# Attention inside a four-layer kernel: row maxima written into two rows of the query stacks, the identity product left out

**Profile.** The page is one execution under the profiler, slowest core; times in us unless marked ns, Lnnn a source line. Parts: engine busy times, 40 slices in busy tenths (PEclk is TensorE's granted clock), DMA queues, the critical chain, the costliest instruction groups (busy, mean ns, idle before and its releaser), DMA issues.

```text
span 799.1 us, 13055 instructions
## 1 busy us (share of the span) xinstructions
PE 748.5 (94%) x4503; PEld 554.2 (69%) x4503; DVE 524.5 (66%) x1138; ACT 374.1 (47%) x666; POOL 454.2 (57%) x657
## 2 busy tenths in 40 slices
PE   8999899999989887979998999999999999999995
PEld 7888555555545556858776777777777777688884
DVE  6644677777767449788967786688878655830124
ACT  5311465666666544633432544535354553553412
POOL 4533133444343224753656875967798596885833
PEclk9999699999999999989999999999999999999998
DMA  9005744555470021544674432643354331252301
GB/s 329 4 1 178 218 142 153 182 186 185 157 264 1 2 101 34 174 155 164 216 242 135 136 115 99 175 149 98 121 159 121 103 96 29 65 159 80 96 0 53
DMA packets 57024, 101.38 MB, mean 127 GB/s; under 512 B 13696, under 2 KB 17280, under 8 KB 54784
## 3 DMA queue, kind: packets, MB, share of 16 engines
q1 hardware_dynamic: 53552, 82.14, 33.4%
q0 software_dynamic: 2304, 16.78, 5.8%
q10 hardware_dynamic: 1104, 1.64, 0.8%
HBM read 74.58 MB, written 27.00 MB: 127 GB/s over the span
## 4 chain that ended last, share of the span: by engine, by line
PE 66%; DVE 14%; ACT 8%; POOL 7%; issue 4%; DMA 0%; DVEq 0%; ACTq 0%; POOLq 0%
PE psum L1646 21%; PE psum L1666 13%; PE psum L1489 8%; PE psum L1761 4%; ACT probs L1082 3%; PE psum L1465 3%; PE psum L1750 2%; PE psum L1546 2%; PE psum L1740 2%; DVE negmax L1404 2%; PE psum L1742 2%; POOL wgu_lo L847 2%; PE psum L1697 1%; POOL h_lo L852 1%; PE psum L1689 1%
## 5 line engine op out<-in xcount | busy, mean ns | idle before, releaser
L1646 PE MATMUL psum<-xt_hi,wgu_hi 128*128 128x512 f32 (+1 forms) x352 | 141.4, 402 | 1.4 <-DVE hf L1252 1.4
L1646 PE MATMUL psum<-xt_hi,wgu_lo 128*128 128x512 f32 (+1 forms) x352 | 139.8, 397 | 0.0
L1646 PE MATMUL psum<-xt_lo,wgu_hi 128*128 128x512 f32 (+1 forms) x352 | 139.0, 395 | 0.0
L847 POOL TENSOR_TENSOR wgu_lo<-raw,wgu_hi 128x512 fp32r<-128x512 f32 (+1 forms) x88 | 116.5, 1328 | 23.9 <-ACT wgu_hi L1025 23.1
L1404 DVE TENSOR_REDUCE negmax<-psum 128x2 f32<-128x1024 f32 (+3 forms) x128 | 104.3, 823 | 37.7 <-PE psum L1550 36.5
L895 POOL TENSOR_SCALAR_AFFINE_SELECT probs<-probs 128x256 f32<-128x256 f32 x128 | 52.1, 407 | 120.6 <-ACT probs L1082 120.2
L1082 ACT ACTIVATE probs<-psum 128x1024 f32<-128x1024 f32 (+3 forms) x128 | 89.5, 709 | 50.5 <-PE psum L1750 48.3
L847 POOL TENSOR_TENSOR wd_lo<-raw,wd_hi 128x512 fp32r<-128x512 f32 (+1 forms) x44 | 58.8, 1342 | 45.6 <-ACT wd_hi L1032 45.4
L1025 ACT ACTIVATE wgu_hi<-raw 128x512 fp32r<-128x512 f32 (+1 forms) x88 | 54.4, 619 | 62.6 <-PE psum L1646 33.7
L1252 DVE TENSOR_TENSOR hf<-sg,psum 128x512 f32<-128x512 f32 (+1 forms) x44 | 30.0, 682 | 79.3 <-PE psum L1646 59.7
L1666 PE MATMUL psum<-wd_hi,h_hi 128*128 128x512 f32 (+1 forms) x176 | 73.7, 419 | 4.1 <-POOL h_lo L852 1.9
(11 more groups left out here) (223 smaller groups left out, 1567.2 us busy)
## 6 DMA issues: line engine op xcount, KB each, us to landing
raw<-full SPq DMA_DIRECT2D x60, 256.0 KB, 2.7
raw<-in_gu_t SPq DMA_DIRECT2D x40, 256.0 KB, 2.9
stage_w<-in_w SPq DMA_DIRECT2D x30, 256.0 KB, 2.9
full<-stage_w SPq DMA_DIRECT2D x30, 256.0 KB, 2.8
xt_hi<-turned POOLq DMA_DIRECT2D x7, 1024.0 KB, 5.3
xt_lo<-turned POOLq DMA_DIRECT2D x7, 1024.0 KB, 7.6
turned<-w_hi SPq DMA_DIRECT2D x52, 128.0 KB, 3.2
turned<-w_lo SPq DMA_DIRECT2D x26, 128.0 KB, 2.5
```

The costliest lines, as they stand in the source:

```text
L847: nc.gpsimd.tensor_tensor(lo, src, hi.bitcast(F32), ALU.subtract).then_inc(sem("w_lo"), 1)
L1646: ins = nc.tensor.matmul(bank[q % 3][0:n, :], (wgu_hi, wgu_lo)[hi_w][:, q % 4, k, 0:n], XT[hi_x][:, k, ch * 512:ch * 512 + 512], start=ite ...
```

**Starting point.**

- median of 3 runs: 799.34 us (796.65 to 801.78)
- the profiled execution: time, span: 801.19 us, 799.1 us
- busy over the span: PE 748.5, DVE 524.5, ACT 374.1, POOL 454.2 us
- mean granted TensorE clock: 0.976
- PLACE steps, first and last: 85.9 us and 268.4 us from the start
- chain that ended last: PE 66%, DVE 14%, ACT 8%, POOL 7%

**Task.**

```python
B, S, D = x.shape            # 2, 512, 512
H, HD = 32, 16
q = apply_rotary((layernorm(x) @ wq).reshape(B, S, H, HD))
k = apply_rotary((layernorm(x) @ wk).reshape(B, S, H, HD))
v = (layernorm(x) @ wv).reshape(B, S, H, HD)
scores = einsum('bqhd,bkhd->bhqk', q, k) / sqrt(HD)
scores = where(causal, scores, finfo.min)
out = einsum('bhqk,bkhd->bqhd', softmax(scores, -1), v).reshape(B, S, D) @ wo
x = x + layernorm(out)
```

**Modification.** The identity product is left out. The four transposing products write 66 partitions of the bank, each overwriting it, and ScalarE copies two rows of each head, in two instructions of 2 partitions x 512 columns, straight into the query stack, which TWO then reads. For that the maxima's rows become rows 0 and 1 of each head's 64, so the fixed rows move from the end of the 64 to their beginning. The list of steps is unchanged.

```diff
-        def q_less_max(g):
-            return w_hi[:, 1 + g % 4 // 2, 2 + g % 2, :]
...
-                        row = 64 * h + HD * copy
+                        row = 64 * h + HD * (copy + 1)
...
-                        sp.dma_start(turned[half, j, 64 * h + 3 * HD:64 * h + 64], a["stack_rows"][j]).then_inc(sem("stack_rows_in"), 16)
+                        sp.dma_start(turned[half, j, 64 * h:64 * h + HD], a["stack_rows"][j]).then_inc(sem("stack_rows_in"), 16)
...
                 elif what == PLACE:
                     act.wait_ge(sem("placed"), g + 1)
-                    nc.scalar.activation(q_less_max(g), bank[6][:, :], ACT.Copy).then_inc(sem("q_less_max"), 1)
+                    for h in range(2):
+                        rows = slice(64 * h, 64 * h + 2)
+                        ins = nc.scalar.activation(q_stack(g)[rows, :], bank[6][rows, :], ACT.Copy)
+                    ins.then_inc(sem("q_less_max"), 1)
...
-                        link(nc.vector.tensor_copy(rows[:, :, :, 3 * HD], negmax[:, g, :, :]))
-                        nc.vector.tensor_tensor(rows[:, :, :, 3 * HD + 1], negmax[:, g, :, :], rows[:, :, :, 3 * HD].bitcast(F32),
+                        link(nc.vector.tensor_copy(rows[:, :, :, 0], negmax[:, g, :, :]))
+                        nc.vector.tensor_tensor(rows[:, :, :, 1], negmax[:, g, :, :], rows[:, :, :, 0].bitcast(F32),
                                                 ALU.subtract).then_inc(sem("max_row"), 1)
...
                     places = g + 1
-                    nc.tensor.matmul(bank[6][:, :], ident_r[:, :], q_stack(g), start=True, stop=False)
                     for t in range(TB):
-                        ins = nc.tensor.matmul(bank[6][:, t * P:(t + 1) * P], max_row[:, t, :], ident_r[:, :], start=False, stop=t == TB - 1)
+                        ins = nc.tensor.matmul(bank[6][0:66, t * P:(t + 1) * P], max_row[:, t, 0:66], ident_r[:, :], start=True, stop=True)
                     ins.then_inc(sem("placed"), 1)
...
                         ins = nc.tensor.matmul(pair_of_banks(e)[:, h, 0:(TB - i) * P], k_stack(g)[rows, i * P:(i + 1) * P],
-                                               q_less_max(g)[rows, i * P:S], start=True, stop=True)
+                                               q_stack(g)[rows, i * P:S], start=True, stop=True)
```

**Outcome.** Run time went up by 1.6%.

The kernel became slower: 810.95 us median of 4 runs (807.32 to 816.17) against 798.75 us (796.65 to 801.78) for the kernel before beside it. The ratio is 1.0155, with a 95% interval of 1.0086 to 1.0224.

What follows compares the result with a forecast made beforehand. TensorE and ScalarE were taken to bind each other: 1.8 us more over 16 periods, less 2 to 3 us given back at the first four PLACE steps, sums to about zero. Forecast 799 us, range 792 to 806 us.

Steps and rivals of the forecast that it cites:

- The place of the loss: Between 86 and 270 us TensorE and ScalarE hold each other; a period loses at its second PLACE, 1.8 us over 16 periods.
- ScalarE's gapless stretch: Behind the second PLACE's copies, ScalarE runs without a gap to the exponential at 187.94, so about 0.1 us is lost.
- The product's saving: On TensorE at each PLACE, leaving out the identity product saves 0.34 us, 11 us for 32 times.
- the size of the added copy: On ScalarE at each PLACE, a copy of 2 partitions costs 0.50 us like one of 128, 16 us for 32 times.
- the balance at the second PLACE: Copies start 0.39 us earlier, at 185.89, the exponential at 186.89 instead of 186.78; about 0.1 us is lost.
- At the first PLACE: Products end 0.34 us earlier, but the exponential behind the copies starts later; TensorE keeps only 0.05 us of gain.
- The credit of 2 to 3 us: At the first four PLACE steps, at lower clock, the identity product is longer and TensorE binds; that gives back 2 to 3 us.
- The alternative named: Second PLACE pays the added copy in full: some 0.5 us a period, 8 us, 807 us; slower by over 1%: 0.19.

**Why the prediction was wrong.**

The prediction was 799 us, no change: the identity product's saving and the added copy would cancel. The measured time was 811 us. **The cause is ScalarE's second copy on the chain that TensorE waits for**: with that copy alone left out the kernel took 785.5 us, 14.7 us less than the kernel before. With the identity product kept, two copies of two rows took 832.3 us and one copy of 128 rows 798.6 us. Held each against the kernel before beside it, three steps give the whole: without the product and with one copy, -14.7 us; a second copy at partition 0 added to that, +18.2 us (to +3.5 us), part of it by the clock; that second copy placed at partition 64, as in the change, +8.7 us (to +12.2 us).

The cost comes in two parts. A period is two pairs of heads with two PLACE steps, the steps that bring the maxima in; ONE is the product that the maxima are taken of, TWO the product whose exponentials follow. The 14 periods between the first and the 15th of ScalarE's copies of heads_t took 12.7 us longer: 5.0 us by the pace at full granted clock (24.18 us for two periods against 23.47 us), and 7.7 us in periods in which the clock fell. The 5 us alone would have left the time near 804 us.

- **The place of the loss was right, its state before was not.** The prediction said that TensorE and ScalarE hold each other, that at the first PLACE of a period the gain is given back to the exponential behind the copies, and that at the second the loss runs down ScalarE's gapless stretch. The trace after shows both: at the first PLACE, ONE starts at 178.54 us, 0.04 us after the exponential behind the copies ends, and at the second the copies, exponentials and the heads_t copy follow on each other on the chain. In the kernel before, this ONE had been read as waiting for ScalarE, and it did not: the exponential ended at 183.72 us, ONE started at 184.00 us, and the chain ran over TensorE alone there. The change used up this slack. In all, TensorE's waits before ONE for exponentials went from 6.8 to 14.8 us, and its waits before TWO for the copies, which the prediction did not name, from nothing to 5.3 us.
- **The product's saving was right, and a little small.** 0.34 us was expected for each PLACE. The four remaining products also became shorter, since their weights have 66 columns instead of 128. A group of the kernel before and one of the kernel after (busy us, mean ns of one):

```profile
L1742 PEld LDWEIGHTS psum<-ident_r,max_row 128*128 128x128 f32 x104 | 15.6, 190 | 1.1
```

```profile
L1741 PEld LDWEIGHTS psum<-ident_r,max_row 128*66 128x66 f32 x98 | 7.8, 137 | 6.2 <-DVE max_row L1413 5.2
```

  From the first of the four to the next product it is 0.39 us, where it was 0.49 us. The Trainium skill, page "TensorE: Matmul & The Clock Gate", section "LDWEIGHTS (loading the stationary operand)", says that a weight load takes its columns divided by 1.2 in ns; by that page the 62 columns less are an estimated 52 ns, and the trace agrees with 53 ns. It does not agree on the whole lengths, 190 and 137 ns where the rule gives an estimated 107 and 55 ns.
- **The step that failed first is the size of the added copy.** The prediction took 0.50 us, ScalarE's distance from the old copy to the next instruction, so 1.00 us for two. The two copies held ScalarE 1.20 us. A copy of two rows at partition 0 does take 0.50 us to the next start, as forecast from the columns; the one at partition 64 overlaps with neither neighbour. With both copies at partition 0 the pair held 0.97 us and the kernel took 802.1 us. Against the change that is 8.7 us less of a loss, and the pace at full clock accounts for most of it: 23.06 us for two periods against 24.18 us, 7.8 us over 14 periods, while both kernels lost alike by the clock (8.9 and 8.6 us).
- So the balance at the second PLACE is this: from the maxima to the first copy it was 0.97 us (185.31 to 186.28) and became 0.54 us (179.86 to 180.40), 0.43 us less; from there to the exponential it was 0.50 us and became 1.21 us, 0.71 us more. That is 0.28 us lost, where 0.16 us was forecast (0.50 us added, 0.34 us saved). At the first PLACE, from the start of its products to the ONE that waits, 2.09 us became 2.14 us: 0.05 us lost, where 0.05 us gained was forecast. Together 0.33 us a period, near the measured 0.355 us, 5 us in all; the forecast had 0.11 us a period, 1.8 us in all.
- **The step that was missing is the granted clock, and it is the larger part.** The prediction worked out every period behind the first four PLACE steps at full clock. The kernel after had 0.88, 0.89 and 0.89 in the stretches of 30 us from 110, 230 and 260 us, where the kernel before had 1.00, 0.94 and 1.00, and 14 periods lost 8.6 us beyond their full-clock pace, against 0.9 us before. The lower clock goes with the second copy, not with the missing product. Of eight kernels measured, the four with one copy (the kernel before, the one that copies in place, and those with one copy at partition 0 or 64) each fell to half clock once in the 14 periods of their profiled execution; the four with two copies fell five times or more. Over the 14 periods TensorE was busy 91 to 93% of the time in the first four and 85 to 89% in the others. That TensorE's waits bring the clock down fits this but is not shown, and its busy share alone does not say when: between 140 and 230 us the kernel after held 1.00 with 25.5 to 26.0 us busy of each 30, less than the 26.5 us of the stretch from 110 us in which it fell. Each of its five falls came right behind TensorE's three waits after a second PLACE (0.36, 0.24 and 0.67 us before the one near 233 us), but the same waits near 183 us (0.36, 0.25 and 0.67 us) were followed by none. A useless product added to TensorE at each PLACE raised its busy time and still left a loss of 7 us.
- The credit of 2 to 3 us that was given for the first four PLACE steps at lower clock did not come to the end: the stage's first heads_t copy, behind them, stood at 105.84 us before and at 105.55 us after.
- The alternative named, slower at 807 us because the added copy is paid in full, was nearest, on another ground: it let the product's saving miss the copy. The saving did reach it, 0.43 us, and was outweighed.

Where the copy is written to does not matter: one copy of all 128 rows written into the query stack in place, with the identity product kept, took 798.6 us, the time of before.

**What to carry to other kernels.**

Splitting one instruction into two that move few partitions saves ScalarE nothing and costs a whole second instruction: in these traces 2 x 512 elements took 0.59 us where 128 x 512 took 0.60 us. Before removing work from the busiest engine, look at what the removal puts on the engine that it waits for in turn: 0.71 us added behind a saving of 0.43 us set the pace here. A sum of durations at full clock gives only part of the loss; look at the granted clock in the stretches where the busiest engine will wait more.

**What the runs showed of the hardware.**

- Neighbouring ScalarE instructions overlap by about 0.1 us: 0.60 us long, 0.50 us to the next start, also for a copy of two partitions at partition 0. The Trainium skill, page "ScalarE: Activation LUTs", section "What ACT_TABLE_LOAD costs", states an overlap of about 93 ns for back-to-back ACTIVATEs; these traces agree for instructions that start at partition 0. The copy of 2 x 512 at partition 64 had none: 0.61 us to the next start alone, and 1.20 us for a pair that had taken 0.97 us at partition 0. Only ScalarE copies out of PSUM were tried, at these two partitions.
- Work added where TensorE seemed to wait was not free: a product of 0.34 us at each PLACE lengthened two periods at full clock from 24.18 to 24.79 us, 0.15 us for each of the four.
- TensorE's granted clock went between full and half for a few microseconds at a time, in a stage in which TensorE was busy 85 to 93% of the time, and in the kernel after none of its waits was longer than 1.2 us there. Over 14 periods the kernel after spent some 20 us at half clock (1.2 GHz) and lost 8.6 us by it; the kernel before spent 3.4 us and lost 0.9 us.
